# Graph attention: message weights and node numbers copied into PSUM for VectorE's reads

## The edit

Two more PSUM banks are used. `nodes` holds a copy of the node numbers 0 to 127, made once before the loop; the one-hot compare reads it there. `weight` holds the message weights: VectorE computes the maximum a second time, into this bank, and its message multiply reads the weights there. The first copy stays in `msg` in SBUF for ScalarE and for TensorE's sums. The semaphore `w_ready` counts four steps a half in place of three.

```diff
+        nodes = c.ps(ctx, "nodes", [P, P])
+        weight = c.ps(ctx, "weight", [P, 2, HK, H])
...
-                                act.wait_ge(w_ready, after(6 * t + 3 * h + 3))
+                                act.wait_ge(w_ready, after(8 * t + 4 * h + 3))
...
+                dve.tensor_copy(nodes[:, :], c.iota[:, :]).then_inc(nodes_ready, 1)
...
-                                dve.tensor_tensor(oh[u % 2][h][:, :, :], spread(c.iota[:, :].unsqueeze(1), [P, HK, P]),
+                                dve.tensor_tensor(oh[u % 2][h][:, :, :], spread(nodes[:, :].unsqueeze(1), [P, HK, P]),
...
                                 dve.tensor_tensor(msg[h][:, :, :, HD], pair[h][:, :, 0, :], pair[h][:, :, 1, :], ALU.max).then_inc(w_ready, 1)
-                                dve.wait_ge(w_ready, after(6 * t + 3 * h + 3))
+                                dve.tensor_tensor(weight[:, h, :, :], pair[h][:, :, 0, :], pair[h][:, :, 1, :], ALU.max).then_inc(w_ready, 1)
+                                dve.wait_ge(w_ready, after(8 * t + 4 * h + 4))
                                 dve.tensor_tensor(msg[h][:, 0:KV, :, 0:HD],
                                                   rows[u][:, h * HK:h * HK + KV, 0:D].rearrange("p k (h d) -> p k h d", h=H),
-                                                  spread(msg[h][:, 0:KV, :, HD:], [P, KV, H, HD]), ALU.mult).then_inc(msg_ready, 1)
+                                                  spread(weight[:, h, 0:KV, :].unsqueeze(3), [P, KV, H, HD]), ALU.mult).then_inc(msg_ready, 1)
```

More of the change, by code:

```diff
@@ L680, in attend_bounded @@
         accp = c.ps(ctx, "accp", [P, 512])
+        nodes = c.ps(ctx, "nodes", [P, P])
+        weight = c.ps(ctx, "weight", [P, 2, HK, H])
         gathered = [[g] for g in c.gathered]
         names = ("idx_ready", "rows_free", "ab_ready", "dve_step", "onehot_ready", "turned", "oht_ready", "fe_ready",
-                 "w_ready", "msg_ready", "last_msg_ready", "main_done", "acc_added", "final_step")
+                 "w_ready", "msg_ready", "last_msg_ready", "main_done", "acc_added", "final_step", "nodes_ready")
         (idx_ready, rows_free, ab_ready, dve_step, onehot_ready, turned, oht_ready, fe_ready,
-         w_ready, msg_ready, last_msg_ready, main_done, acc_added, final_step) = (s(n) for n in names)
+         w_ready, msg_ready, last_msg_ready, main_done, acc_added, final_step, nodes_ready) = (s(n) for n in names)
         run_st = s("run_st")
@@ L793, in _ @@
                 dve.memset(c.acc[:, :, :], 0.0).then_inc(final_step, 1)
+                dve.tensor_copy(nodes[:, :], c.iota[:, :]).then_inc(nodes_ready, 1)
                 dve.sem_inc(rows_free, NR)
                 dve.wait_ge(final_step, after(1))
+                dve.wait_ge(nodes_ready, after(1))
                 r = dve.alloc_register(f"{c.phase}_pairs")
@@ L836, in _ @@
                                                   AX.X, ALU.add).then_inc(w_ready, 1)
-                                dve.wait_ge(w_ready, after(6 * t + 3 * h + 1))
+                                dve.wait_ge(w_ready, after(8 * t + 4 * h + 1))
                                 dve.tensor_tensor(pair[h][:, :, :, :].rearrange("p k n h -> p k (n h)"),
@@ L840, in _ @@
                                                   factor[h][:, :, :], ALU.mult).then_inc(w_ready, 1)
-                                dve.wait_ge(w_ready, after(6 * t + 3 * h + 2))
+                                dve.wait_ge(w_ready, after(8 * t + 4 * h + 2))
                                 dve.tensor_tensor(msg[h][:, :, :, HD], pair[h][:, :, 0, :], pair[h][:, :, 1, :], ALU.max).then_inc(w_ready, 1)
-                                dve.wait_ge(w_ready, after(6 * t + 3 * h + 3))
+                                dve.tensor_tensor(weight[:, h, :, :], pair[h][:, :, 0, :], pair[h][:, :, 1, :], ALU.max).then_inc(w_ready, 1)
+                                dve.wait_ge(w_ready, after(8 * t + 4 * h + 4))
                                 dve.tensor_tensor(msg[h][:, 0:KV, :, 0:HD],
                                                   rows[u][:, h * HK:h * HK + KV, 0:D].rearrange("p k (h d) -> p k h d", h=H),
-                                                  spread(msg[h][:, 0:KV, :, HD:], [P, KV, H, HD]), ALU.mult).then_inc(msg_ready, 1)
+                                                  spread(weight[:, h, 0:KV, :].unsqueeze(3), [P, KV, H, HD]), ALU.mult).then_inc(msg_ready, 1)
                             dve.reg_add(r, r, 1)
```

## What the kernel has to compute

```python
ft = (content @ W).reshape(N, H, D)            # H = 4 heads of D = 64
e = (s_src + p_src)[src] + (s_dst + p_dst)[dst]
e = leaky_relu(e, negative_slope=0.2)
ex = exp(e - segment_max(e, dst)[dst])
a = ex / segment_sum(ex, dst)[dst]
out = segment_sum(ft[src] * a[:, :, None], dst)
```

## Where the time went without the edit

| What | Value |
|---|---|
| median of 3 runs (lowest, highest) | 5770.33 us (5769.07, 5780.24) |
| profiled execution, its own time; span | 5787.94 us; 5786.2 us |
| GpSimd L567, gather issues, 1568 | 1685.2 us busy, mean 1075 ns, idle before them 717.2 us, 485.7 of it "issue" |
| the same, 400 to 1600 us: lowest / median / highest | 942 / 946 / 1726 ns |
| VectorE L844, message multiply, 488 | 467.8 us, mean 959 ns |
| VectorE L825, one-hot compare, 488 | 322.6 us, mean 695 ns |
| VectorE L842, maximum of the products, 400 of them between 400 and 2200 us | 75.8 us, mean 189 ns |
| one-hot compares (two a pair) in 400 to 700 us; in 1900 to 2200 us | 60; 72 |
| second multiplies of two pairs of the same chunk start at | 1968.56 and 1975.51 us, 6.95 us apart |

### One profiled run, no edit

One profiled execution on the slowest core, in us unless ns is written; L12 is line 12 of the kernel. 1 busy time (PEld: TensorE's weight loads), 2 busy tenths in 40 slices (PEclk: granted clock), 3 DMA queues, 4 the chain that ended last, 5 costly groups with the idle time before them and its releaser, 6 DMA issues. The chain is left out here.

```text
span 5786.2 us, 95311 instructions
## 1 busy us (share of the span) xinstructions
PE 3958.3 (68%) x17648; PEld 2615.4 (45%) x17779; DVE 2348.6 (41%) x5888; ACT 1585.1 (27%) x4088; POOL 3514.0 (61%) x3481
## 2 busy tenths in 40 slices
PE   3466666667666676622599657888887777877867
PEld 2344445455555555411366423444454444443434
DVE  3444555555555666645122422323222222322321
ACT  1233334344444444411133411111121111111112
POOL 0277777777777777423222157656666666676674
PEclk8687888888898989855699868999999999998998
DMA  2233333333333333211322566544445555565554
GB/s 79 67 100 100 99 99 97 97 97 97 95 96 95 95 94 93 61 29 42 111 85 94 176 209 160 141 126 129 130 132 147 145 141 136 146 162 144 147 159 109
DMA packets 430399, 659.74 MB, mean 114 GB/s; under 512 B 220062, under 2 KB 287757, under 8 KB 430183
## 3 DMA queue, kind: packets, MB, share of 16 engines
q0 software_dynamic: 195008, 576.06, 35.7%
q1 hardware_dynamic: 199662, 50.18, 4.1%
q10 hardware_dynamic: 35641, 32.63, 1.8%
HBM read 597.26 MB, written 62.19 MB: 114 GB/s over the span
## 5 line engine op out<-in xcount | busy, mean ns | idle before, releaser
L567 POOL DMA_INDIRECT attend_bounded_rows<-rows_attention,attend_bounded_idx x1568 | 1685.2, 1075 | 717.2 <-issue 485.7
L1770 POOL DMA_INDIRECT sums_and_experts_rows<-rows_sums,sums_and_experts_idx x1664 | 1597.4, 960 | 817.7 <-issue 489.3
L785 PE MATMUL attend_bounded_accp<-attend_bounded_msg,attend_bounded_oh 128*128 128x260 f32 x3904 | 1184.7, 470 | 330.1 <-DVE attend_bounded_msg L844 328.8
L785 PEld LDWEIGHTS attend_bounded_accp<-attend_bounded_msg,attend_bounded_oh 128*128 128x128 f32 x3904 | 911.2, 239 | 528.3 <-issue 347.1
L1819 PE MATMUL sums_and_experts_accp<-sums_and_experts_rows,sums_and_experts_oh 128*128 x1573 | 591.8, 403 | 450.0 <-issue 183.4
L1958 ACT ACTIVATE sums_and_experts_hid<-sums_and_experts_up,all_aff 128x512 f32<-128x512 f32 (+1 forms) x416 | 311.0, 752 | 1132.4 <-PE sums_and_experts_up L1860 628.7
L744 ACT ACTIVATE attend_bounded_msg<-attend_bounded_rows,attend_bounded_msg 128x64 f32<-128x64 f32 x1952 | 519.2, 337 | 271.5 <-DVE attend_bounded_msg L842 265.7
L1819 PEld LDWEIGHTS sums_and_experts_accp<-sums_and_experts_rows,sums_and_experts_oh 128*128 x1658 | 164.3, 99 | 852.4 <-issue 796.4
L1820 PE MATMUL sums_and_experts_accp<-sums_and_experts_rows,sums_and_experts_oh 128*128 x1658 | 474.8, 286 | 80.4 <-SPq L1786 47.4
L2057 DVE TENSOR_TENSOR sums_and_experts_oh<-sums_and_experts_nodes,all_dst_all 128x256 f32 x829 | 354.9, 428 | 352.4 <-issue 249.2
L844 DVE TENSOR_TENSOR attend_bounded_msg<-attend_bounded_rows,attend_bounded_msg 128x768 f32<-128x768 f32 x488 | 467.8, 959 | 16.9
(11 more groups left out here) (259 smaller groups left out, 3788.2 us busy)
## 6 DMA issues: line engine op xcount, KB each, us to landing
sums_and_experts_rows<-rows_sums,sums_and_experts_idx POOLq DMA_INDIRECT x1664, 3.1
attend_bounded_rows<-rows_attention,attend_bounded_idx POOLq DMA_INDIRECT x1568
experts_gelu_rows<-slot_rows SPq DMA_DIRECT2D x28, 516.0 KB, 3.8
src_runs<-src_units SPq DMA_DIRECT2D x829, 1.0 KB
collect_y<-results POOLq DMA_DIRECT2D x14, 896.0 KB, 7.5
rows_sums<-collect_thirds SPq DMA_DIRECT2D x7, 1344.0 KB, 5.1
sums_and_experts_own<-turned_rows ACTq DMA_DIRECT2D x53, 128.0 KB, 3.0
rows_attention<-project_rows SPq DMA_DIRECT2D x7, 910.0 KB, 4.2
```

The costliest lines, as they stand in the source:

```text
L567: pool.indirect_dma_start(rows[u][:, k, :], None, tab, bass.IndirectOffsetOnAxis(ap=idx[u][:, k:k + 1], axis=0)).then_inc(gathered[u][k * ...
L785: last = pe.matmul(accp[:, 0:H * A], oh[u % 2][h][:, k, :], msg[h][:, k, :, :].rearrange("p h a -> p (h a)"), start=(h == 0 and k == 0), s ...
L1770: pool.indirect_dma_start(rows[k][:, u, :], None, tab, bass.IndirectOffsetOnAxis(ap=idx[:, u, k:k + 1], axis=0)).then_inc(gathered[u], 16)
```

## Forecast, written ahead of the run

GpSimd's back-to-back gather issues were taken to bound the attention stage. Of about 204 us of excess, savings per chunk, limited by VectorE's chain, summed to about 85 us, giving 5690 us, 8 in 10 between 5640 and 5765.

## On the chip

The kernel now needs 1.5% less time.

| What | Before | After |
|---|---|---|
| median (lowest to highest), 4 runs each | 5773.03 us (5769.07 to 5780.24) | 5690.46 us (5681.31 to 5696.26) |
| ratio of the times | | 0.9854, 95% interval 0.9836 to 0.9872 |
| profiled execution, its own time; span | 5787.94 us; 5786.2 us | 5681.31 us; 5679.5 us |
| first gather issue of the attention | 240.5 us | 240.3 us |
| last accumulate of the attention's loop | 2444.1 us | 2361.2 us |

The account below looks back on a forecast made before the run.

Parts of the forecast that it names:

- The excess is (1.075 - 0.945) x 1568 = 204 us, and the change can free it.: Attention's gather issues on GpSimd: mean 1.075 us against 0.95 undisturbed; about 204 us of excess caused by VectorE can be freed.
- It won't all come: VectorE's chain is close behind.: Attention loop: VectorE needs 8.57 us for a pair opening a chunk, 6.95 for a second pair, limiting the gain.
- none for the rest: Late attention chunks: VectorE needs about 11.2 us per chunk against today's 11.2, so nothing is saved.
- The second maximum costs about 0.3 us a pair.: VectorE in the attention loop: a second small maximum per half, 0.19 us each, partly overlapped, estimated at 0.3 us per pair.
- 0.7 to 0.85 us for about 70 chunks, 0.5 to 0.7 for 55.: Savings per chunk summed over the attention stage, with none for the remaining chunks: about 85 us.
- GpSimd's new time for a chunk: Early attention chunks: GpSimd's new 10.05 us against old 10.76, with VectorE at about 9.3, so 0.7 us is saved.
- The way to the slow side: VectorE's chain 0.85 us longer in each of 244 pairs sets the pace; about 5830 us; chance of slower 0.10.

## Looking back

### Why the prediction was right

The prediction was 5690 us (range 5640 to 5765); 5690.46 us was measured. The main cause is the one it named: GpSimd's gather issues were held up by VectorE's compare and multiply, which read two operands from SBUF, and one PSUM operand each ends that. The issue's mean fell from 1075 to 945 ns, 203.0 us in all; with both copies made but kept in SBUF the issue's mean was 1085 ns again and the kernel took 5798.1 us, 1.0034 of before (1.0022 to 1.0047).

Point by point:

- "The excess is (1.075 - 0.945) x 1568 = 204 us, and the change can free it." Right: 203.0 us were freed. Moving the node numbers alone freed 69.6 us and gained 33 us of time; moving the weights alone freed 140.0 us and gained 53 us. The multiply held GpSimd up more than its share of VectorE's busy time (468 of 790 us) would say.
- "It won't all come: VectorE's chain is close behind." Right in that a second chain, which VectorE's operations run through, is close behind the gathers and makes 203 us into 83. Windows of the one-hot compares, two to a pair, show where. In the kernel before (stretch; us, VectorE busy and count; granted TensorE clock, DMA share, GB/s):

```profile
400.00:700.00 300.00, 38.88 (x60) 0.82 0.38 100
700.00:1000.00 300.00, 40.84 (x62) 0.84 0.38 98
1000.00:1300.00 300.00, 43.60 (x66) 0.84 0.37 97
1300.00:1600.00 300.00, 45.20 (x68) 0.86 0.36 96
1600.00:1900.00 300.00, 47.74 (x72) 0.90 0.35 95
1900.00:2200.00 300.00, 47.82 (x72) 0.89 0.35 95
```

The same of the kernel after:

```profile
400.00:700.00 300.00, 41.40 (x64) 0.83 0.41 108
700.00:1000.00 300.00, 44.39 (x69) 0.86 0.41 107
1000.00:1300.00 300.00, 46.80 (x72) 0.88 0.41 107
1300.00:1600.00 300.00, 47.12 (x72) 0.89 0.37 99
1600.00:1900.00 300.00, 46.98 (x72) 0.90 0.34 93
1900.00:2200.00 300.00, 47.72 (x73) 0.90 0.33 90
```

  Between 400 and 1600 us the changed kernel does 277 compares in place of 256, 10.5 pairs more; at the 8.33 us of a pair later on (600 us for 72 pairs) that is 87 us, close to the 82.9 us by which the loop became shorter. From 1600 to 2200 us the changed kernel does 145 and the old one 144: nothing is gained, as the prediction's sum had it ("none for the rest"). With only half of the gathers issued, in one run, the loop did 70 to 74 compares in every such stretch, so about 72 is the pace of the chain and not of the gathers; the last accumulate came at 2309.9 us, against 2361.2 with all gathers. The chain isn't VectorE's work alone: from 1600 to 2200 us of the changed kernel VectorE is busy for 370 of the 600 us and waits 83 us for TensorE's results, and 123 us are "issue" before the first operation of a chunk. Over the whole loop that last item is VectorE's largest idle time:

```profile
L824 DVE TENSOR_SCALAR attend_bounded_dl<-all_dst_all,all_base 128x8 f32 x244 | 59.9, 246 | 472.4 <-issue 472.4
```

  It falls on 196 of the 244 pairs, one a chunk, at 2.4 us each, was there before the change too (470.8 us), and is more than the 203 us that were freed. In the program VectorE there waits for the chunk's last messages and reads the next chunk's range of blocks into registers; what shortening it would give was not tried.
- "The second maximum costs about 0.3 us a pair." Too high. Between the start of the first maximum and that of the multiply there are 0.30 us (1944.68 to 1944.98 us) in place of 0.22 (1951.52 to 1951.74): 0.08 us a half, 0.16 us a pair. With the second maximum left out, the loop's last accumulate came 9.4 us earlier in the one trace there is, too little to size it by. An error of this size was small beside the sum, since it counts only where the chain sets the pace.
- "0.7 to 0.85 us for about 70 chunks, 0.5 to 0.7 for 55." The sum, 85 us, met the measured 82.9 us of the loop. That it is so near is partly luck: in two other runs the loop's gain in a single trace and the gain of the medians lay 8 and 10 us apart, the maximum was put too high by 0.14 us a pair, the chain was sized from a few pairs, and two terms don't come out of the prediction's own figures. GpSimd's new time for a chunk is 8 x (0.945 + 0.30) = 9.96 us, as measured early (300 us for 241 issues), and not 10.05. A late chunk of 36 / 26.75 = 1.35 pairs takes the chain 8.57 + 0.35 x 6.95 + 1.35 x 0.3 = 11.4 us and not 11.2, which would have made the late part slower; with the 0.16 us a pair that the maximum took it is 11.2, as written.
- The way to the slow side, a second maximum at its full 0.22 us a half and PSUM reads that lengthen VectorE's compare and multiply by 0.1 us each, did not come: the maximum added 0.08 us a half, and both operations became 5 to 8 ns shorter.

The trace shows the wait that took the place of the hold-up: GpSimd's idle time before its issues rose from 717.2 to 837.0 us, in gaps such as 4.42 us where a chunk's first issue waits. That it waits for a free row buffer is read from the program; the profile calls it "issue".

The Trainium skill, "SBUF — State Buffer", section "Who interferes with whom", says that a VectorE instruction with two SBUF inputs contends with a GpSimd instruction that reads SBUF, and one with at most one SBUF input outside the two-port modes does not. The gather issue takes its row numbers from `idx` in SBUF, and the runs agree: 1.68 us beside the two-input multiply, 0.94 us beside the one with a PSUM input. Of VectorE's two-port modes the page also says that the one that comes second is blocked fully. For a two-input instruction one row here comes near to that: the issue that started 0.10 us after a two-input multiply of 0.96 us lost 0.74 us, most of the 0.86 us that was left of the multiply.

### What to carry to other kernels

Where GpSimd issues gathers back to back, look at the longest issue and not only the mean, and at what VectorE does beside it: an operation with two SBUF operands that lies beside the long issues, and one with a PSUM operand beside the short ones, price the gain before anything is built. Then find the chain that comes next, here the one through VectorE, TensorE and ScalarE, because it caps what the freed engine gives: 203 us were freed and 83 arrived. A small operand that is read again and again is the cheap one to move, here 128 node numbers copied once (69.6 us of issue time freed) and 16 weights a partition and half at 0.08 us (140.0 us freed).

### What was not expected of the hardware

- In one run a gather issue was held for 12 us, to all appearance by a VectorE copy of 0.16 us. With the node numbers copied from SBUF to SBUF, right behind a memset of 10.68 us on the same queue, the stage's first issue took 13.35 us and ended after the copy; with the copy going to PSUM (0.27 us) issues ran at 0.95 us all through the same memset. The issue began 1.6 us before the memset did and at 0.95 us would have been over by then, so the hold-up began while the copy was still behind the memset. That it is the copy's claim on GpSimd's access, made ahead of its turn, is inferred from this one pair of runs and was not tried otherwise.
- The compare held GpSimd up less per microsecond than the multiply: 69.6 us of 323 us of compares (22%), 140.0 us of 468 us of multiplies (30%). Which of length, position beside the issues or operand shape makes the difference was not tried.
